# SyncE's order of landing and release in the edge gathers, and expert results accumulated by scatters

**Trace summary.** One profiled execution on the slowest core, in us unless ns is written; L12 is line 12 of the kernel. 1 busy time (PEld: TensorE's weight loads), 2 busy tenths in 40 slices (PEclk: granted clock), 3 DMA queues, 4 the chain that ended last, 5 costly groups with the idle time before them and its releaser, 6 DMA issues. The chain is left out here.

```text
span 4103.3 us, 81563 instructions
## 1 busy us (share of the span) xinstructions
PE 2908.1 (71%) x14287; PEld 1865.6 (45%) x14288; DVE 2481.6 (60%) x6562; ACT 1739.7 (42%) x3970; POOL 1807.3 (44%) x1837
## 2 busy tenths in 40 slices
PE   3479977777667777767777655555699998299950
PEld 3221134333334333344344333434477777299950
DVE  5479988777777777778777711111355554944431
ACT  1005544555534555534555455555322222166630
POOL 1200035666655666656666666666300000333336
PEclk9679989999989999989999955555699996599975
DMA  6000035666655666656666666666411112222235
GB/s 216 19 0 0 0 98 155 180 180 180 180 143 160 181 181 181 181 142 165 182 181 181 174 184 182 182 183 182 117 55 56 51 56 68 92 83 84 85 110 175
DMA packets 213956, 534.11 MB, mean 130 GB/s; under 512 B 34967, under 2 KB 91215, under 8 KB 213772
## 3 DMA queue, kind: packets, MB, share of 16 engines
q0 software_dynamic: 136768, 444.23, 40.2%
q1 hardware_dynamic: 77132, 89.25, 6.7%
HBM read 486.50 MB, written 46.82 MB: 130 GB/s over the span
## 5 line engine op out<-in xcount | busy, mean ns | idle before, releaser
L977 POOL DMA_INDIRECT rows<-split_rows,other x1568 | 1514.3, 966 | 1205.6 <-SPq L949 605.4
L1137 PE MATMUL gps<-rows,hot 128*128 x1952 | 748.4, 395 | 702.6 <-SPq L941 381.0
L1003 ACT ACTIVATE apart<-ramp,minus 128x128 f32<-128x128 f32 x1952 | 676.9, 394 | 1176.4 <-PE gps L1139 1164.1
L1137 PEld LDWEIGHTS gps<-rows,hot 128*128 128x128 f32 x1952 | 448.2, 230 | 1092.2 <-issue 1091.9
L1085 DVE TENSOR_TENSOR acc<-acc,gps 128x258 f32 x976 | 412.7, 423 | 822.6 <-PE gps L1139 798.0
L711 PE MATMUL e_pp<-e_to_tile,e_to_slot 125*128 125x488 f16 x3200 | 870.9, 387 | 26.0 <-DVE e_to_tile L636 11.4
L629 DVE SCALAR_TENSOR_TENSOR e_to_slot<-ramp,e_colsum,e_parts 125x256 f16<-125x256 f16 x1600 | 753.6, 475 | 2.4 <-DVE e_before L619 1.9
L1139 PE MATMUL gps<-rows,hot 128*128 x1952 | 623.8, 331 | 0.0
L636 DVE TENSOR_SCALAR e_to_tile<-ramp,e_before 125x488 f16<-125x488 f16 x1500 | 530.7, 354 | 0.0
L1007 ACT ACTIVATE hot<-apart,g_one 128x256 fp32r<-128x256 f32 x976 | 495.8, 508 | 31.6
L1139 PEld LDWEIGHTS gps<-rows,hot 128*128 128x128 f32 x1952 | 461.6, 236 | 2.5
(11 more groups left out here) (331 smaller groups left out, 4172.1 us busy)
## 6 DMA issues: line engine op xcount, KB each, us to landing
rows<-split_rows,other POOLq DMA_INDIRECT x1568
y_rows<-y SPq DMA_DIRECT2D x56, 256.0 KB, 2.2
split_rows<-both SPq DMA_DIRECT2D x49, 257.0 KB, 3.1
uparts<-split_rows SPq DMA_DIRECT2D x49, 257.0 KB, 2.7
raw<-in_w_dram SPq DMA_DIRECT2D x16, 512.0 KB, 4.4
x_rows<-ux SPq DMA_DIRECT2D x49, 128.0 KB, 1.7
x_rows<-x SPq DMA_DIRECT2D x49, 128.0 KB, 1.7
cx<-x_rows SPq DMA_DIRECT2D x7, 896.0 KB, 6.1
```

The source lines that it names most:

```text
L977: nc.gpsimd.indirect_dma_start(out=rows[:, at:at + SPLIT].bitcast(F32), out_offset=None, in_=A.split_dram[:, :], in_offset=bass.IndirectOf ...
L1003: last = nc.scalar.activation(apart[:, q % 2, g, :], T.ramp32[:, :], ACT.Square, bias=minus[:, ch % 2, bass.ds(t, 1)])
L1137: nc.tensor.matmul(ps[:, q % 2, 0:ACOLS], w, rows[:, bass.ds(at + g * SPLIT, ACOLS)], start=g == 0, stop=False)
```

**Timings so far.**

- median of 3 runs: 4110.17 us (4109.84 to 4114.09)
- the profiled execution: 4105.1 us, span 4103.3 us
- busy: TensorE, VectorE, GpSimd, ScalarE: 71%, 60%, 44%, 42%
- edge gathers (L977), 1568: first at 550.9 us, last at 2919.6 us, median 947 ns each
- GpSimd idle before them, ended by SyncE (L949): 605.4 us
- TensorE idle before a visit (L1137), most of it ended by SyncE (L941): 702.6 us in all, 381.0 us by SyncE
- store of a pair's results (L1633): 256 KB, 2.2 us to landing

**Reference program.**

```python
xn = layernorm(x)
# msgs gathered by one end of an edge, summed by the other, both ways
agg = segment_sum((xn @ W.T + b)[src], dst, N); agg = agg / max(count, 1)
x = x + gru_like(agg_in, agg_out, xn) + linear_attention(xn)      # x1
# mixture of experts: 8 experts, the best 2 of each node, hidden width 512
x2 = layernorm(x)
y = gelu(x2 @ W1[e] + b1[e]) @ W2[e] + b2[e]
out = x + sum of y over the node's two experts
```

**Change tried.** SyncE's loop in the aggregation now takes the units one by one: it waits for the landing of unit m and reports it, then waits for the last visit to unit m and reports the buffer free, and only then turns to unit m+1. Before, the release of unit m-2 followed the report of unit m. The four numbers of last visits that a round of four units needs are loaded at its start; before, one was loaded ahead of each release.

The results of the experts no longer go to an array of their own. GpSimd scatters each pair's 256 rows with an accumulating DMA onto the rows of x1 in DRAM, one pair after the other. The sort now carries node numbers plus one, so that unfilled slots read zero; these get spare rows behind x1 of their own, so that each slot has a row to add to. The combining stage shrinks to four copies from x1 to the output, DRAM to DRAM.

```diff
@@ -934,31 +934,21 @@
             sp.dma_start(ends[0:EP, :], dst).then_inc(ends_in, 16)
             for t, h in ((R.slot_i, 0), (R.tile_i, 1)):
                 sp.dma_start(t[0:EP, :], src[:, h * CC:(h + 1) * CC]).then_inc(ends_in, 16)
-            LAG = 2
-
-            def arrived(m, q):
-                sp.wait_ge(got[q], (m - q) * (UNIT * 16 // RING) + UNIT * 16)
-                sp.sem_inc(landed, 1)
-
-            def release(ch, m):
-                _, v = nc.values_load_multi_w_load_instructions(
-                    last_visit[0:1, ch % 2, bass.ds(m, 1)], engines=(mybir.EngineType.SP,),
+
+            def one_round(ch, i, start):
+                _, last = nc.values_load_multi_w_load_instructions(
+                    last_visit[0:1, ch % 2, bass.ds(i * RING, RING)], engines=(mybir.EngineType.SP,),
                     min_val=1, max_val=NCH * VISITS + RING,
                     skip_runtime_bounds_check_because="the table's values are counts of visits")
-                sp.wait_ge(pe_done, v[0] & 1023)
-                sp.sem_inc(free, 1)
+                for q in range(RING):
+                    sp.wait_ge(got[q], (i * RING + start) * (UNIT * 16 // RING) + UNIT * 16)
+                    sp.sem_inc(landed, 1)
+                    sp.wait_ge(pe_done, last[q] & 1023)
+                    sp.sem_inc(free, 1)
             for ch in range(NCH):
                 sp.wait_ge(decoded, ch + 1)
-                for q in range(RING):
-                    arrived(ch * UNITS + q, q)
-                    if q >= LAG:
-                        release(ch, q - LAG)
-                with sp.Fori(1, UNITS // RING) as i:
-                    for q in range(RING):
-                        arrived(i * RING + (ch * UNITS + q), q)
-                        release(ch, i * RING + (q - LAG))
-                for m in range(UNITS - LAG, UNITS):
-                    release(ch, m)
+                with sp.Fori(0, UNITS // RING) as i:
...
         def _(pool):
-            nc.gpsimd.iota(token[:, :], pattern=[[0, 2], [P, NBLK]], base=0, channel_multiplier=1).then_inc(tok_ok, 1)
+            nc.gpsimd.iota(token[:, :], pattern=[[P, 2 * NBLK]], base=1, channel_multiplier=1).then_inc(tok_ok, 1)
+            nc.gpsimd.iota(spare[:, :], pattern=[[P, XTILES]], base=NBLK * P + 1, channel_multiplier=1).then_inc(tok_ok, 1)
...
             sort.slots(0)
-            c.after(dve, nc.vector.tensor_copy(T.slot_of[:, :], R.slot_i[:, :]))
             pairs(R.n_group, dve, lambda g, k: sort.spread(0, g, PERX, k))
             dve.wait_ge(R.done, 1)
             c.after(dve, nc.vector.tensor_copy(low_part[:, :], R.pp[0][:, 0:XTILES]))
-            c.after(dve, nc.vector.scalar_tensor_tensor(out=T.tokens[:, 0:XTILES], in0=R.pp[1][:, 0:XTILES],
+            c.after(dve, nc.vector.scalar_tensor_tensor(out=flat[:, :], in0=R.pp[1][:, 0:XTILES],
                                                         scalar=float(1 << LOW), in1=low_part[:, :],
                                                         op0=ALU.mult, op1=ALU.add))
+
+            c.after(dve, nc.vector.tensor_scalar(low_part[:, :], flat[:, :], float(NBLK * P), -float(NBLK * P),
+                                                 ALU.is_gt, ALU.mult))
+            c.after(dve, nc.vector.tensor_tensor(flat[:, :], flat[:, :], low_part[:, :], ALU.add))
+            c.after(dve, nc.vector.tensor_scalar(T.tokens[:, 0:XTILES], flat[:, :], 1.0, 0.0, ALU.subtract, ALU.max))
+
+            c.after(dve, nc.vector.tensor_copy(low_part[:, :], spare[:, :]))
+            c.after(dve, nc.vector.scalar_tensor_tensor(out=low_part[:, :], in0=flat[:, :], scalar=0.0, in1=low_part[:, :],
+                                                        op0=ALU.is_equal, op1=ALU.mult))
+            c.after(dve, nc.vector.scalar_tensor_tensor(out=T.home[:, 0:XTILES], in0=flat[:, :], scalar=1.0,
+                                                        in1=low_part[:, :], op0=ALU.subtract, op1=ALU.add))
...
         def skewed(eng, *stages):
 
             lag = max(n for _, n in stages)
-            for t in range(RING):
+            peeled = -(-lag // RING)
+            for t in range(peeled * RING):
                 for f, n in stages:
                     if t >= n:
                         f(t - n, (t - n) % RING)
-            with eng.Fori(1, ROUNDS) as i:
+            with eng.Fori(peeled, ROUNDS) as i:
                 for q in range(RING):
                     for f, n in stages:
                         f(i * RING + (q - n), (q - n) % RING)
...
-        @block.sync
-        def _(sp):
-            def store(t, k):
...
         @block.gpsimd
         def _(pool):
-            with pool.Fori(0, ROUNDS) as i:
-                for q in range(RING):
-                    t = i * RING + q
-                    T.gate_pool.wait(pool, idx_ok, t + 1)
-                    T.gate_pool.wait(pool, tx, t + 1)
-                    for g in range(XPAIR):
-                        nc.gpsimd.indirect_dma_start(
-                            out=rows[:, q, g, :], out_offset=None, in_=A.x2_dram[:, :],
-                            in_offset=bass.IndirectOffsetOnAxis(ap=idx_st[:, q, g:g + 1], axis=0)).then_inc(got[q], 16)
+            def gather(t, q):
+                T.gate_pool.wait(pool, idx_ok, t + 1)
+                T.gate_pool.wait(pool, tx, t + 1)
+                for g in range(XPAIR):
+                    nc.gpsimd.indirect_dma_start(
+                        out=rows[:, q, g, :], out_offset=None, in_=A.x2_dram[:, :],
+                        in_offset=bass.IndirectOffsetOnAxis(ap=idx_st[:, q, g:g + 1], axis=0)).then_inc(got[q], 16)
+
+            def landed(t, q):
+
+                return (t - 1 - (q - 1) % 2) * (8 * XPAIR) + 16 * XPAIR
+
+            def scatter(t, q):
+                T.gate_pool.wait(pool, home_ok, t + 1)
+                T.gate_pool.wait(pool, y_ok, t + 3)
+                if behind(t, 1):
+                    T.gate_pool.wait(pool, y_out[(q - 1) % 2], landed(t, q))
+                for g in range(XPAIR):
+                    nc.gpsimd.indirect_dma_start(
+                        out=A.x1_dram[:, :], out_offset=bass.IndirectOffsetOnAxis(ap=home_st[:, q, g:g + 1], axis=0),
+                        in_=y[:, q % 2, g, :], in_offset=None, compute_op=ALU.add).then_inc(y_out[q % 2], 16)
+            skewed(pool, (gather, 0), (scatter, RING + 1))
+            for k in range(2):
+                pool.wait_ge(y_out[k], 16 * XPAIR * (XPAIRS // 2))
...
-            skewed(act, (split_x, 0), (stage_high, 0), (gelu, 1))
+
+            def stage_home(t, q):
+                if behind(t, RING):
+                    act.wait_ge(y_out[q % 2], (t - q % 2 - (RING - 2)) * (8 * XPAIR))
+                nc.scalar.copy(home_st[:, q, :], T.home[:, bass.ds(t * XPAIR, XPAIR)]).then_inc(home_ok, 1)
+            skewed(act, (split_x, 0), (stage_high, 0), (gelu, 1), (stage_home, 1))
...
                 if behind(t, 2):
-                    dve.wait_ge(y_out[q % 2], (t - q % 2) * 8)
+                    dve.wait_ge(y_out[q % 2], (t - q % 2) * (8 * XPAIR))
...
@@ -1757,58 +1773,26 @@
 
     ctx = ExitStack()
     with ctx:
-        def sb(name, shape, dt=F32):
-            return ctx.enter_context(nc.sbuf_tensor(name, shape, dt))
-        NG = 7
-        yy = sb("cy", [P, 2, 2, NG, D])
-        x1 = sb("cx1", [P, 2, NG, D])
+        NG = 4
         block = ctx.enter_context(nc.Block())
-        sum_ok, done = s("c_sum"), s("c_done")
-        got, x_in, out_ok = ([s(f"c_{n}{k}") for k in range(2)] for n in ("got", "xin", "out"))
...
+        out_ok = [s(f"c_out{k}") for k in range(2)]
+
+        def flat(a, i):
+            v = a[0:NODES, :].rearrange("n f -> (n f)").rearrange("(p c) -> p c", p=P)
+            w = v.shape[1] // NG
+            return v[:, i * w:(i + 1) * w]
+
+        @block.scalar
+        def _(act):
+            for i in range(1, NG, 2):
+                act.dma_start(flat(A.out, i), flat(A.x1_dram, i)).then_inc(out_ok[1], 16)
+            act.wait_ge(out_ok[1], 16 * (NG // 2))
 
         @block.sync
         def _(sp):
-            def load(i):
...
+            for i in range(0, NG, 2):
+                sp.dma_start(flat(A.out, i), flat(A.x1_dram, i)).then_inc(out_ok[0], 16)
+            sp.wait_ge(out_ok[0], 16 * (NG // 2))
...
         A.x1_dram, A.x2_dram = (
-            nc.dram_tensor(f"{n}_rows", [NP, D], F32).ap() for n in ("x1", "x2"))
+            nc.dram_tensor(f"{n}_rows", [NP + spare, D], F32).ap() for n, spare in (("x1", XTILES * P), ("x2", 0)))
         A.split_dram = nc.dram_tensor("split_rows", [NP, SPLIT], F32).ap()
-        A.y_dram = nc.dram_tensor("y_rows", [XTILES * P, D], F32).ap()
...
-        T.slot_of = sb("slot_of", [P, 2 * NBLK], I32)
+        T.home = sb("home", [P, XTILES], I32)
```

More of the change, by code:

```diff
@@ L936, in _ @@
                 sp.dma_start(t[0:EP, :], src[:, h * CC:(h + 1) * CC]).then_inc(ends_in, 16)
-            LAG = 2
-            def arrived(m, q):
```

(39 more changed lines are left out.)

**Effect.** The kernel now needs 6.8% less time.

The changed kernel takes 3829.64 us (median of 4 runs, 3826.03 to 3834.01); the kernel before, timed beside it, 4110.01 us (4106.87 to 4114.09). The ratio is 0.9318, 95% interval 0.9302 to 0.9334: 280 us less. The forecast was 3825 us.

What follows compares the result with a forecast made beforehand. Gathers, held to two in flight by SyncE's order of reports, were taken to pace the aggregation. 4110 - 220 (aggregation) - 80 (combining) + 2 (sort) gave about 3812, set at 3825 us for the trip's possible cost in mixed chapters; range 3740 to 3930.

Steps and rivals of the forecast that it cites:

- The gathers were bound by late releases: Aggregation: SyncE's order keeps two of four buffers in flight, 3.02 us a unit; releasing at once allows three gathers.
- The size in the aggregation: Aggregation: 150 us gained of TensorE's 243 us of waits in the mixed chapters, 70 us in the last: 220 us.
- The trip from TensorE to SyncE and back as a price: Aggregation: 0.5 to 0.8 us a unit, hidden by the sort's matmuls but not in the last chapter, put at 2.65 us.
- The forecast's slower case: Aggregation: the trip takes 1.5 us with its loads, uncovered in every unit; 3.4 us a unit, about 4320 us; chance 0.05.
- The loads by fours: SyncE's loop in the aggregation: four table loads a round, named only as part of the price, without a size.
- Nothing lost in the experts: Experts: a pair takes 8.6 us, GpSimd's issues about 5 us, a scatter has two pairs' time to land; no loss.
- The combining stage: End of the run: 143 us before, about 60 us for the 6.4 MB copy and last scatter's landing; 80 us gained.

**Why the time was right, and which steps behind it were not.**

The main cause of the 280 us is the order in which SyncE reports: with the new order alone, and the rest of the kernel as before, the kernel took 3894.13 against 4123.11 us (ratio 0.9449), and the aggregation 2145.9 against 2364.9 us (the latter in a trace from another chip). The scatters give the rest: on the same chip the kernel with both parts (the four numbers loaded one at a time) took 3827.92 us, 66 us less than the order alone.

- **The gathers were bound by late releases: right.** The forecast said that a buffer was freed only when the unit two further on had landed, so that two gathers were in flight. Releasing at once took the fourth chapter from 2.92 us a unit to 2.55, and GpSimd's waits for a release there from 137.9 to 14.0 us; its two issues with their gaps take 2.52 us. Releasing one unit late in place of two gave the same (500.3 against 499.7 us for the chapter): one round of gather, landing and release took 6.0 us in the kernel before (2602.71 to 2608.71), and spread over three units in place of two that is 2.0 us each, less than GpSimd's 2.52.
- **The size in the aggregation: close, in part by luck.** Forecast 150 us in the three mixed chapters, less 13 us allowed for the trip below, and 70 in the last; measured 140.2 and 72.6. The 150 us was a judgement, 150 of the 243 us that TensorE waited for landings between 520 and 2220 us, and this stretch left out the last 133 us of the third chapter. Over all three chapters the wait was 269.5 us and fell to 123.7, by 145.8 us, near the 140.2 us gained. What bounds the mixed chapters now, at 2.83 us a unit, is not shown.
- **The trip from TensorE to SyncE and back as a price: too dear.** With the new order a unit's landing is reported only after TensorE's last visit to the unit ahead and SyncE's release. The forecast put this trip at 0.5 to 0.8 us and took 2.65 us a unit in the last chapter on its account. TensorE did stand 0.44 us for it where the next landing was in, but it had the time. The kernel that reports a unit before it releases the one ahead makes no such trip, and was no faster: 3830.34 us. Three gathers in flight keep GpSimd going, so in the last chapter it is GpSimd that sets the unit, 2.55 us on the mean. The gain there is the forecast one only because the forecast also counted the kernel before from 3.0 us, and its fourth chapter took 572.1 / 196 = 2.92. The forecast's slower case, 3.4 us a unit, comes by its own terms to 4329 us, not 4320.
- **The loads by fours: not seen as a part of its own.** SyncE needs the number of a unit's last visit before it can release the unit; the change loads four at the start of a round, where one was loaded ahead of each release. With the old order kept and only the loads made by fours, the kernel took 4005.19 us, 118 us less than the kernel before, about half of the order's 229. A single load stood between a landing and the release, 0.41 us on a path that bound the kernel. In the new order the same load stands beside TensorE's visits and costs nothing: the aggregation took 2150.5 us with single loads and 2152.1 with fours. The two edits mend the same path; their gains don't add up.
- **Nothing lost in the experts: wrong, by 42.6 us.** The forecast let GpSimd's two scatters fit beside its two gathers within a pair's time. Two numbers behind this step failed. The pace of a pair was taken as 480 us / 56 = 8.6 us, from a stretch that held the token sort too; from first to last result it was 338.4 us over 55 intervals, 6.15 us, TensorE's own pace (busy 337 of 340 us). And four issues of GpSimd were put at about 5 us, with a scatter priced like a gather; a scatter that accumulates takes GpSimd 1.69 us at the median and 2.20 us beside one of VectorE's operations, and GpSimd's round of four issues with their gaps takes 7.20 us in one pair of the trace; the stage's mean is 6.93 us a pair. So GpSimd became the bound. With one scatter of two left out the stage took 337.8 us, with plain scatters 338.4 us, with all of them accumulating 381.0. VectorE's 157.1 us of waiting for landings is only where this shows: with one scatter left out a landing still took 3.9 us, and the stage was fast again.
- **The combining stage: too small, by 32.5 us.** Forecast 80 us, measured 112.5. The forecast put what remains at about 60 us, without a working, and it is 37.8 us from the last result to the end; and it read the stage before as 143 us, where it was 150.3 by the same marks. The last scatters take until 3801.18 us, and the four copies of 1.6 MB then end within 23 us, 6.4 MB / 23 us = 278 GB/s.

So that the sum came out within 5 us is luck: a loss of 42.6 us that wasn't seen was nearly made up by the combining stage's gain, 32.5 us larger than forecast, and by the aggregation's, 5.8 us larger than the 207 us forecast for it. The direction rests on the aggregation, and its mechanism was read rightly.

The Trainium skill bears on two of these points. "DMA: Bandwidth & Descriptors", section "SWDGE vs HWDGE vs iDMA", says that accumulation during a DMA is to be had from GpSimd only. The trace agrees in so far as the results' stores stood on SyncE's queue before and all 112 accumulating scatters on GpSimd after; so the change moved work to an engine whose price had to be read. The same page, section "Rules for kernel authors", says to wait for the earlier DMA's semaphore before an accumulation on the same bytes; this is the wait between scatters of two pairs here, and no run shows it left out.

**What to carry to other kernels.**

When a buffer is released by a third engine, ask what that engine waits for ahead of the release: here a release stood behind a landing two units later and a register load, and either edit to that path was worth over 100 us, though all engines were well short of full. When two edits mend the same path, price each alone and don't add them. Before moving stores to another engine, take the pace of the stage from its first to its last result, and price the new instruction by its own kind: an accumulating scatter is not a gather.

**What the runs showed of the hardware.**

- An accumulating indirect scatter of 128 rows of 1 KB took GpSimd 1.689 us at the median and landed 3.9 us after its issue began; the same scatter without accumulation took 0.989 us and landed after 2.4 us.
- An indirect issue of GpSimd that starts while VectorE runs an operation with two inputs in SBUF is longer and ends a fixed time after that operation. In the kernel whose scatters overwrite and don't accumulate:
```profile
3644.10 2.03 POOL L1641 DMA_INDIRECT xrows<-x_rows,xidx  x1 [0.30 <-issue]
3646.43 0.97 POOL L1641 DMA_INDIRECT xrows<-x_rows,xidx  x1 [0.30 <-issue]
```
```profile
3644.03 1.23 DVE L1714 TENSOR_TENSOR htl<-act_h,hth 128x1024 fp32r<-128x1024 f32 x1 [3.07 <-ACT hth L1688]
```
The first gather starts 0.07 us after VectorE's subtraction, and ends 0.87 us after it (3646.13 against 3645.26), where its neighbour takes 0.97 us in all. Of the 50 gathers of this kernel that start during the subtraction 49 end 0.83 to 0.87 us after it. The kernel before shows the same in its combining stage: VectorE's addition of two SBUF tiles and the gather beside it.
```profile
3976.45 2.03 DVE L1788 TENSOR_TENSOR cx<-cx,cy 128x1792 f32<-128x1792 f32 x1 [23.02 <-DMA cy<-y_rows,slot_of]
```
```profile
3977.30 2.00 POOL L1778 DMA_INDIRECT cy<-y_rows,slot_of  x1 [0.30 <-issue]
```
It ends 0.82 us after the addition. In the changed kernel 33 accumulating scatters start during the same subtraction; they take 1.78 to 2.44 us and end 1.46 to 1.50 us after it, where those that start while VectorE is idle take 1.55 to 1.63. The Trainium skill, "SBUF — State Buffer", section "SBUF: two separate sides", says that VectorE and GpSimd hold a shared pair of ports exclusively for a whole instruction, among others when a VectorE operation has two SBUF inputs and GpSimd reads SBUF. By that rule an issue begun beside such an operation ends a fixed time after it, and both traces agree, with 0.87 and 0.82 us. Gathers that started within 0.05 us of the subtraction's start didn't wait. In the kernel with one scatter of two left out there are 26 of them; they took 0.95 us, and the subtraction beside them 1.26 to 1.30 us in place of 1.23:
```profile
3557.31 1.30 DVE L1714 TENSOR_TENSOR htl<-act_h,hth 128x1024 fp32r<-128x1024 f32 x1 [3.04 <-ACT hth L1688]
```
```profile
3557.35 0.95 POOL L1641 DMA_INDIRECT xrows<-x_rows,xidx  x1 [0.30 <-issue]
```
- Loading one table number into a register of SyncE cost about 0.41 us where it stood on the path (0.48 against 0.07 us between TensorE's start on a landing and GpSimd's next issue; 0.53 against 0.13 us between SyncE's two increments, at the median of the stage). The load instruction itself took 0.27 us at the median in the kernel before.
